# The first expert block's opening work placed in the nearest-keys attention's last section, its constant rows filled by group

## The chip, the cores and the metric

The kernel runs on one core of a Trainium2 chip. Its engines work side by side, each through its own queue in order: TensorE (PE; its weight loads are listed as PEld), VectorE (DVE), ScalarE (ACT), GpSimd (POOL) and SyncE (SP), which here issues every DMA. They are tied together by semaphores. The metric is the time of one execution in device microseconds; the median over the runs counts.

## The reference

A model of four layers over x of 4 batches, 1024 tokens and 128 features, each layer added to x after a layer norm: a nearest-keys attention, an expert block, a causal attention, and the expert block again with the same weights. The part at issue is the passage from the first layer to the second:

```python
def nearest(x):                       # x: layer-normed, heads of 16
    q, v = relu(x @ enc_q), relu(x @ enc_v)
    dist = sqrt((diff(q, window of 64 keys) ** 2 * metric).sum(-1) + 1e-8)
    infl = exp(-the 32 smallest dist); infl /= infl.sum() + 1e-8
    return (q * (infl @ v_near + hebbian(q))) @ decoder

def experts(x):                       # x: layer-normed
    q, k, v = x @ qw + qb, x @ kw + kb, x @ vw + vb     # 16 query heads, 4 key heads, of 8
    src = rmsnorm(x + softmax(q @ k.T / sqrt(8)) @ v @ ow + ob)
    return rmsnorm(src + mixture_of_8_experts(src))

x = x + nearest(layernorm(x))
x = x + experts(layernorm(x))
```

## The kernel before, in words

The program is a row of sections. At the end of a section every engine drains and reports, SP clears the semaphores and releases all engines at once (`end_section`, L140 to L158); nothing of a later section starts before that, unless it is written into the earlier one.

**Start.** SP issues all loads of the first layer (L1911) and every engine waits for them at a barrier.

**Window sections (nearest-keys attention).** One section per batch; three run in a loop, the last (batch 3) is written out with `more=False`. Each handles 8 tiles j of 128 tokens. PE: `distances(j+2)`, then `decode(j-1)` (L595, L597), `weights_T(j)` (L576), `context(j)` (L588). DVE: `nearness` (L670), `select` (four rounds of MAX8 and MATCH_REPLACE, L687 and L690, with `residual(j-2)`, L723, in the second round), `weights` (L698, writes `wsel`), `gather(j-1)` (L717, writes `gout`). POOL: `by_head`, then `summed` and `normalise` (L534). ACT: `influence(j+1)` (square root and exponential, L626, L629, each with a table load) and `transposed(j)` (L635). With `more=True`, tiles 4 to 7 also carry the next batch's layer norm and projections: moments on DVE at j = 4, centring and scaling on POOL at j = 6, turning and projection on PE at j = 6 ahead of `decode(5)`, their copies on ACT at j = 6 on both sides of `influence(7)`. With `more=False` they don't.

**First section of the first expert block.** For batch 0: the layer norm (DVE L179, L182, L1123; POOL L1042, L1038), turning into `f_zT` (PE L948, ACT L206), projections q, k and v (PE L952, L957, ACT L997, L1000; the values turned by PE L963 and copied by DVE L1127), and the splitting of q and k into three bf16 parts `high`, `middle`, `low` (ACT L1004 to L1011, and the differences, called rests, on DVE L1017 to L1029). SP issues the block's weight loads first (L1922), then writes the parts to DRAM (`parts_sync`, L1198, L1199), then reads them back as matmul operands, one group u of four query heads and one key head at a time (`operands_sync`, 18 DMAs a group, L1213, L1219); groups 0 to 2 here. The operands' constant rows are filled before that: ones in `k_op` by POOL, zeros in `q_op` by DVE (L1997, L2068), whole tensors in two instructions each. Then PE makes the scores of group 0 (L1240) and DVE takes their row maxima (L1255), 64 of each, before the section ends and the attention of batch 0 begins.

The lines of this chain in the code:

```python
sp.wait_ge(filled, len(f_fills))          # experts_block of SP, L1925
sp.wait_ge(blank, 2)
for u in range(F_KV - 1):
    operands_sync(sp, u)
...
pe.wait_ge(ld[0], 16 * SLOT_LOADS)        # experts_block of PE, ahead of the maxima
```

Of the kernel before, what the change touches and what calls it, by code (L numbers as in the profile page):

```python
# [19 lines left out]
P = 128  # L20
# [74 lines left out]
def program(nc, t, out):  # L95

    ctx = ExitStack()
    with ctx:
# [126 lines left out]

        actx = ExitStack()
# [3 lines left out]

        a_wq = load(asb("a_wq", [P, A_HEADS, A_DIM]), t["L0_attn_a_enc_q"].rearrange("n d e -> d n e"))
# [26 lines left out]
        kn = asb("kn", [P, WINDOW + T + WIDE - KEYS])  # L258
        qn = asb("qn", [P, T])
        mqq = asb("mqq", [P, T])  # L260
        qq = asb("qq", [P, T])
# [12 lines left out]
        spread = asb("spread", [P, NT * A_HEADS, A_DIM])  # L274
        heb = asb("heb", [P, T])
        AHEAD_A = 4
        FIRST = AHEAD_A - 1
        qblk = asb("qblk", [P, AHEAD_A, GROUPS, A_HEADS, GROUP])
        nblk = asb("nblk", [P, AHEAD_A, GROUPS, A_HEADS, GROUP])
# [232 lines left out]
        def windows_pool(pool, b, more):  # L512
# [24 lines left out]
            for j in range(NT):  # L537
# [83 lines left out]
        def windows_scalar(act, more):  # L621
# [38 lines left out]
        def windows_vector(dve, b, more):  # L660
# [65 lines left out]
            for j in range(NT):  # L726
# [49 lines left out]
        f_qw = fload(sb("f_qw", [P, P]), t["L0_ffn_qw"])  # L776
        KV = F_KV * F_DIM
        f_kvw = sb("f_kvw", [P, 2 * KV])
        fload(f_kvw[:, 0:KV], t["L0_ffn_kw"])
        fload(f_kvw[:, KV:], t["L0_ffn_vw"])  # L780
        f_qb = fload(sb("f_qb", [P, 1]), t["L0_ffn_qb"].rearrange("(p o) -> p o", o=1))
        f_kvb = sb("f_kvb", [2 * KV, 1])
        fload(f_kvb[0:KV, :], t["L0_ffn_kb"].rearrange("(p o) -> p o", o=1))
        fload(f_kvb[KV:, :], t["L0_ffn_vb"].rearrange("(p o) -> p o", o=1))
        FIRST_LOADS = len(f_loads)
# [5 lines left out]
        k_part = sb("k_part", [KV, 3, T], BF16)  # L791
        q_op = sb("q_op", [P, F_HEADS // 2, T], BF16)
        k_op = sb("k_op", [P, F_KV, T], BF16)
        v_next = sb("v_next", [P, NT, F_KV, F_DIM])
# [55 lines left out]
        f_fills = [(k_op[TILE - 32:TILE, :, :], 1.0), (k_op[2 * TILE - 32:, :, :], 1.0),  # L850
# [1405 lines left out]
```

## Time and profile before

| what | value |
|---|---|
| median of 3 runs | 3858.79 us (3858.19 to 3864.36) |
| the profiled execution's own time | 3862.85 us, its span 3861.1 us |
| PE busy | 3265.3 us (85%) |
| DVE busy | 2821.0 us (73%) |
| ACT busy | 1916.6 us (50%) |
| POOL busy | 974.6 us (25%) |
| DMA read and written | 53.1 MB, 14 GB/s over the span |

Busy shares are averages over sections with different limits, so they say little about one place. The page's table of 40 slices of 96.5 us each shows PE at 7 tenths in the seventh, 4 in the eighth and 8 in the ninth: in the eighth lies the passage from the last window section to the first expert section. Times in the rows are microseconds from the span's start. A bracket at a row's end gives how long its engine stood idle before it and who ended that.

### The profile page before, as it was taken

The page shows a single profiled execution, that of the slowest core. Times are in us where ns is not written, and L with a number is a line of the kernel's source. Part 1 is how long each engine was busy: PE and PEld are TensorE (multiplying, and loading weights), DVE is VectorE, ACT ScalarE, POOL GpSimd, SP SyncE. Part 2 cuts the span into 40 slices and gives each one's busy share as a digit, 9 for nine tenths or more (in the row PEclk, how much of TensorE's full clock was granted, in tenths as well). Part 3 has the DMA queues.
Part 4 walks back from the last instruction along what each step waited for, and adds up shares of the span by engine and source line. Part 5 has one row for each costly group of instructions (what it writes and reads, how often), then busy time and mean ns, then how long its engine had stood idle before and what let it go on. Part 6 is the DMA issues. An engine that isn't in the chain of part 4 may idle for free.

```text
span 3861.1 us, 67261 instructions
## 1 busy us (share of the span) xinstructions
PE 3265.3 (85%) x23994; PEld 1880.6 (49%) x23994; DVE 2821.0 (73%) x8213; ACT 1916.6 (50%) x3607; POOL 974.6 (25%) x938
## 2 busy tenths in 40 slices
PE   4777777489898898987999999999789898898987
PEld 3666667222225234255676767766422225234255
DVE  4877887688884876824787878878788885866723
ACT  2333332168784774852333333333178784765852
POOL 3545445110110200000454545555210110200000
PEclk7777777689999999998999999999799999999998
DMA  2010110100010000000000000000100010000000
GB/s 63 1 34 0 33 33 1 58 24 14 8 30 8 5 27 7 2 1 6 29 1 1 1 1 1 1 1 29 29 24 19 3 30 8 14 18 7 2 1 22
DMA packets 64943, 57.97 MB, mean 15 GB/s; under 512 B 14496, under 2 KB 48480, under 8 KB 64608
## 3 DMA queue, kind: packets, MB, share of 16 engines
q1 hardware_dynamic: 64608, 53.68, 5.3%
q8 instruction: 189, 3.10, 0.4%
q14 instruction: 146, 1.20, 0.1%
HBM read 40.94 MB, written 12.19 MB: 14 GB/s over the span
## 4 chain that ended last, share of the span: by engine, by line
PE 58%; DVE 24%; ACT 6%; issue 6%; POOL 2%; DMA 2%; SPq 1%; PEldq 0%; DVEq 0%; another core or an unknown queue 0%; ACTq 0%; PEld 0%; POOLq 0%
DVE mpart L1255 11%; PE ps L1322 8%; PE ps L1752 6%; PE ps L1453 6%; PE ps L1724 6%; PE ps L1464 6%; PE ps L1310 5%; PE ps L1240 5%; PE ps L1738 3%; DVE work L690 3%; ACT probs L1438 3%; PE ps L1637 3%; DVE best L687 2%; PE ps L564 2%; PE ps L588 2%
## 5 line engine op out<-in xcount | busy, mean ns | idle before, releaser
L1255 DVE TENSOR_REDUCE mpart<-ps 128x1 f32<-128x512 f32 x2048 | 1256.2, 682 | 156.5 <-PE ps L1240 144.6
L1438 ACT ACTIVATE probs<-ps 128x512 f32<-128x512 f32 x2048 | 1112.8, 597 | 428.4 <-PE ps L1310 382.7
L1322 PE MATMUL ps<-probs,v_aug 128*32 128x256 f32 x8192 | 665.7, 398 | 22.8 <-ACT attT L1430 13.4
L1240 PE MATMUL ps<-k_op,q_op 62*128 62x512 bf16 x2048 | 422.7, 409 | 156.3 <-DVE mpart L1255 135.4
L1310 PE MATMUL ps<-q_op,k_op 64*128 64x512 bf16 x2048 | 410.3, 396 | 72.2 <-SPq L150 26.2
L1777 ACT ACTIVATE c_p<-ps,c_shift 128x128 f32<-128x128 f32 (+7 forms) x256 | 189.6, 741 | 566.0 <-DVE c_shift L1817 565.8
L1502 DVE SCALAR_TENSOR_TENSOR src<-ps,wt,src 128x128 f32<-128x128 f32 x512 | 144.2, 345 | 419.1 <-PE ps L1464 419.1
L1880 POOL TENSOR_TENSOR c_p<-c_p,c_rec 128x128 f32<-128x128 f32 (+7 forms) x256 | 293.3, 1146 | 241.0 <-DVE c_rec L1824 240.3
L1310 PEld LDWEIGHTS ps<-q_op,k_op 64*128 64x128 bf16 x2048 | 99.4, 93 | 507.8 <-ACT probs L1438 402.5
L1752 PEld LDWEIGHTS ps<-c_pT,c_v 128*128 128x128 f32 x2304 | 286.4, 192 | 60.1 <-issue 58.4
L1322 PEld LDWEIGHTS ps<-probs,v_aug 128*32 128x32 f32 x8192 | 164.5, 108 | 294.5 <-issue 224.6
L1724 PE MATMUL ps<-qk 128*128 128x512 f32 (+3 forms) x768 | 294.9, 494 | 14.5 <-issue 10.3
L1752 PE MATMUL ps<-c_pT,c_v 128*128 128x128 f32 x2304 | 298.6, 275 | 1.5 <-DVE c_rT L1841 0.8
L1814 DVE TENSOR_REDUCE c_max<-ps 128x1 f32<-128x128 f32 (+7 forms) x256 | 193.4, 756 | 135.0 <-PE ps L1726 132.5
L1479 ACT ACTIVATE hT<-ps 128x1024 f32<-128x1024 f32 x128 | 131.0, 1024 | 299.7 <-PE ps L1453 299.6
L1240 PEld LDWEIGHTS ps<-k_op,q_op 62*128 62x128 bf16 x2048 | 100.3, 94 | 364.6 <-DVE mpart L1255 328.0
L1464 PEld LDWEIGHTS ps<-f_w,hT 128*128 128x128 f32 x2048 | 247.5, 192 | 57.4 <-issue 55.7
L1464 PE MATMUL ps<-f_w,hT 128*128 128x128 f32 x2048 | 248.0, 275 | 0.0
L1453 PE MATMUL ps<-srcT,f_w 128*128 128x512 f32 x512 | 244.4, 603 | 0.0
L1687 POOL TENSOR_TENSOR qk<-rot_c,rot_s 128x512 f32<-128x512 f32 x128 | 165.2, 1290 | 217.3 <-DVE rot_s L1678 181.5
L1738 PE MATMUL ps<-ident,c_p 128*128 128x128 f32 x1152 | 176.0, 276 | 18.3 <-DVE c_pT L1832 14.7
L635 ACT COPY wT<-ps 96x1024 f32<-96x1024 f32 x32 | 32.2, 1006 | 301.6 <-PE ps L576 301.6
(251 smaller groups left out, 4712.7 us busy)
## 6 DMA issues: line engine op xcount, KB each, us to landing
q_op<-q_dram SPq DMA_DIRECT2D x384, 32.0 KB
v_win<-v_dram SPq DMA_DIRECT2D x32, 320.0 KB, 7.2
q_dram<-q_part SPq DMA_DIRECT2D x24, 256.0 KB, 2.1
k_op<-k_dram SPq DMA_DIRECT2D x64, 48.0 KB
v_dram<-v_tok SPq DMA_DIRECT2D x4, 512.0 KB, 3.5
f_w<-in_L_ffn_w SPq DMA_DIRECT2D x2, 1024.0 KB
k_op<-k_dram SPq DMA_DIRECT2D x64, 32.0 KB
q_op<-sh SPq DMA_DIRECT2D x128, 4.0 KB, 1.7
```

The lines of the kernel that those rows point to most:

```text
L1240: pe.matmul(PS[:, MAX_AT + (i + r) % MAX_BANKS, :], q_op[rows, 2 * u + p, qt * P:(qt + 1) * P], k_op[rows, u, half * HALF:(half + 1) * HAL ...
L1255: dve.tensor_reduce(mpart[:, col:col + 1], PS[:, MAX_AT + (i + r) % MAX_BANKS, :], AX, ALU.max).then_inc(F["mxd"], 1)
L1310: pe.matmul(PS[:, (i + r) % SCORE_BANKS, :], k_op[rows, u, kt * P:(kt + 1) * P], q_op[rows, 2 * u + p, qh * HALF:(qh + 1) * HALF], start=T ...
L1322: ins = pe.matmul(PS[32 * h:32 * h + 32, 6, cols], v_aug[:, kt, u, :], probs[:, g % 2, h, cols], start=(kt == 0 and part == 0), stop=(kt = ...
L1438: act.activation(probs[:, g % 2, h, :], PS[:, i % SCORE_BANKS, :], ACT.Exp, scale=scale).then_inc(F["p"], 1)
L1453: ins = pe.matmul(PS[:, 2 * (i % 2) + f, :], f_w1[:, e, f * P:(f + 1) * P], srcT[:, c * HALF:(c + 1) * HALF], start=True, stop=True)
L1464: ins = pe.matmul(PS[:, 4 + i % 2, j * P:(j + 1) * P], hT[:, i % 2, f, j * P:(j + 1) * P], f_w2[:, e, f, :], start=(f == 0), stop=(f == FF ...
L1724: ins = pe.matmul(o, q, qk[:, h % 2, 1, a * P:e * P], start=True, stop=not diag)
L1738: ins = pe.transpose(PS[:, 4 + c, (kt - a) * P:(kt - a + 1) * P], c_p[:, n % DEPTH, kt * P:(kt + 1) * P], ident[:, :])
L1752: ins = pe.matmul(PS[:, 6, (i % 4) * P:(i % 4 + 1) * P], c_v[:, h % 2, kt, :], c_pT[:, n % 2, kt * P:(kt + 1) * P], start=(kt == 0), stop= ...
L1814: dve.tensor_reduce(c_max[:, k:k + 1], banks(2 * (n % 2), 2)[:, 0:(i + 1) * P], AX, ALU.max).then_inc(C["m0"], 1)
L1880: pool.tensor_tensor(p, p, c_rec[:, n % DEPTH:n % DEPTH + 1].to_broadcast([P, w]), ALU.mult).then_inc(C["pn"], 1)
```

## The change

- **Moments, root, scaling.** In the last window section DVE takes batch 0's moments at j = 4 (`norm_moments`), POOL the root at j = 5 (`mean_root_pool`) and the centring and scaling at j = 6 (`scaled_pool_window`).
- **Projections.** PE turns and projects at j = 6, ahead of `decode(5)`, into banks 0 to 3, which the distances no longer use; ACT copies `f_zT` ahead of `influence(7)` and q, k, v behind it.
- **Parts.** ACT makes `high` and `middle` at j = 7 ahead of `transposed(7)`; the rests are made by POOL (by DVE before) at j = 7 ahead of `normalise(7)`; DVE copies the values at j = 7 behind `gather(6)`. SP writes the parts to DRAM in that section.
- **First expert section.** What is left is the filling, the reading back of operands, the weight loads and the maxima. The constant rows are filled in eight instructions on each of DVE and POOL, and group u is read once its four are done. SP issues the weight loads behind the operands of groups 0 to 2 (before: ahead of the parts).
- **Start.** The six loads of projection weights and biases (L1922 before) are issued at the start of the program, behind the first two loads there.
- **Places.** Tensors that are dead by then (`nblk`, `kn`, `qq`, `mqq`, `spread`) are allocated where the parts will lie.

The diff, cut to its core (the tensors moved in the allocation, and the parameter `bank` handed through `piece_tensor`, `piece_scalar` and `piece_vector`, are left out):

```diff
@@ windows_pool
+                if not more and j == NT - 3:
+                    mean_root_pool(pool)
+                if not more and j == NT - 2:
+                    scaled_pool_window(pool, 0)
+                if not more and j == NT - 1:
+                    rests(pool)
                 if j < NT - 1:
                     summed(j)
                 normalise(j)
...
+        OPENING = [(("zt", 0), 0), (("zt", 1), 1), (("q", 0), 2), (("q", 1), 3), (("kv", 0), 0), (("kv", 1), 1), (("v", 0), 2)]
@@ windows_tensor
+                if not more and j == NT - 2:
+                    pe.wait_ge(A["near"], 2 * NT)
+                    for piece, bank in OPENING:
+                        piece_tensor(pe, piece, False, True, bank=bank)
...
                 if j >= 1:
                     decode(j - 1)
@@ windows_scalar
+                if not more and j == NT - 2:
+                    for piece, bank in OPENING[0:2]:
+                        piece_scalar(act, piece, False, True, bank=bank)
                 if j + 1 < NT:
                     influence(j + 1)
+                if not more and j == NT - 2:
+                    for piece, bank in OPENING[2:6]:
+                        piece_scalar(act, piece, False, True, bank=bank)
+                if not more and j == NT - 1:
+                    for piece in (("high", 0), ("high", 1), ("middle", 0), ("middle", 1)):
+                        piece_scalar(act, piece, False, True)
@@ windows_vector
-                if more and j == NT - 4:
+                if j == NT - 4:
                     for c in range(2):
-                        norm_moments(dve, b + 1, c)
+                        norm_moments(dve, b + 1 if more else 0, c)
+                if not more and j == NT - 1:
+                    piece_vector(dve, ("v", 0), 0, False, True, bank=2)
@@ constant rows
-        f_fills = [(k_op[TILE - 32:TILE, :, :], 1.0), (k_op[2 * TILE - 32:, :, :], 1.0),
+        f_fills = [(k_op[TILE * (r + 1) - 32:TILE * (r + 1), u, :], 1.0) for u in range(F_KV) for r in range(2)]
+        f_fills += [
@@ sync
-            with sp.Fori(0, B) as b:
+            with sp.Fori(0, B - 1) as b:
                 window_sync(sp)
                 end_section(sp, "sp", b + (NSEC_A + 1))
+            window_sync(sp)
+            parts_sync(sp)
+            end_section(sp, "sp", NSEC_A + B)
             def experts_block(first, ready):
-                for i, (dst, s) in enumerate(f_loads):
-                    if not ready or i >= FIRST_LOADS:
-                        sp.dma_start(dst, s).then_inc(weights_in if i < FIRST_LOADS else loaded, 16)
                 if not ready:
-                    parts_sync(sp)
-                    sp.wait_ge(filled, len(f_fills))
-                    sp.wait_ge(blank, 2)
                     for u in range(F_KV - 1):
+                        sp.wait_ge(filled, 2 * (u + 1))
+                        sp.wait_ge(blank, 2 * (u + 1))
                         operands_sync(sp, u)
+                for dst, s in f_loads:
+                    sp.dma_start(dst, s).then_inc(loaded, 16)
                 shift_sync(sp, 0, 0)
@@ vector, experts_block
-                    for piece in pieces(False, True):
-                        piece_vector(dve, piece, 0, False, True, first=True, spare=True)
-                        if piece == ("normed", 1):
-                            for r in range(2):
-                                dve.memset(q_op[TILE * (r + 1) - 32:TILE * (r + 1), :, :], 0.0).then_inc(blank, 1)
+                    for u in range(F_KV):
+                        for r in range(2):
+                            dve.memset(q_op[TILE * (r + 1) - 32:TILE * (r + 1), 2 * u:2 * u + 2, :], 0.0).then_inc(blank, 1)
                     dve.wait_ge(filled, len(f_fills))
-                    take_values(dve)
-                    rests(dve)
+                    take_values(dve, made=False)
```

PE's queue in the last window section, from tile 5's turning (`wn`) and context (`v_win`) to tile 6's turning, before:

```order
L576 MATMUL ps<-ident,wn 96x128 x8
L588 MATMUL ps<-wT,v_win 128x128 x8
L595 MATMUL ps<-a_dec,heb 128x128
L597 MATMUL ps<-a_dec,gout 128x128 x8
L576 MATMUL ps<-ident,wn 96x128 x8
```

and now:

```order
L594 MATMUL ps<-ident,wn 96x128 x8
L606 MATMUL ps<-wT,v_win 128x128 x8
L972 MATMUL ps<-ident,z 128x128 x8
L976 MATMUL ps<-f_zT,f_qw 128x512 x2
L981 MATMUL ps<-f_zT,f_kvw 64x512 x2
L987 MATMUL ps<-ident,kvf 128x64 x8
L613 MATMUL ps<-a_dec,heb 128x128
L615 MATMUL ps<-a_dec,gout 128x128 x8
L594 MATMUL ps<-ident,wn 96x128 x8
```

Four groups of matmuls, each of which reads what ACT copied from the one before, stand between `context(5)` and `decode(5)` (the `a_dec` rows).

SP's queue in the first expert section, which opens with the weight loads, before (from the last of these on; the parts' two rows come three times):

```order
L1922 DMA lower<-in_c_lower 128x512
L1198 DMA q_dram<-q_part 128x1024
L1199 DMA k_dram<-k_part 32x1024
...
L1213 DMA q_op<-q_dram 8x2x1024 x6
L1219 DMA k_op<-k_dram 24x1x1024 x2
L1213 DMA q_op<-q_dram 8x2x1024 x4
```


and now (the ISA row clears the semaphores and so opens the section):

```order
L1217 DMA q_dram<-q_part 128x1024
L1218 DMA k_dram<-k_part 32x1024
L150 ISA
L1232 DMA q_op<-q_dram 8x2x1024 x6
L1238 DMA k_op<-k_dram 24x1x1024 x2
L1232 DMA q_op<-q_dram 8x2x1024 x4
```

The writing of the parts now stands ahead of the section's opening, and the reading of the operands is the first thing behind it.

POOL's queue at the end of the last window section, from the last row of `summed(6)` on, before:

```order
L524 TENSOR_TENSOR wrec<-wsum,eps 128x8
L534 TENSOR_TENSOR wn<-wsel,wrec 128x8x80 x2
L1042 TENSOR_SCALAR rstd<-mv 128x8
L1038 TENSOR_TENSOR rstd<-rstd,eps 128x8
L1997 MEMSET k_op 32x4096 x2
```

and now:

```order
L534 TENSOR_TENSOR wrec<-wsum,eps 128x8
L544 TENSOR_TENSOR wn<-wsel,wrec 128x8x80
L1041 TENSOR_TENSOR q_rest<-qf,q_part 128x1024
L1045 TENSOR_TENSOR k_rest<-kvf,k_part 32x1024
L1049 TENSOR_TENSOR q_part<-q_rest,q_part 128x1024
L1053 TENSOR_TENSOR k_part<-k_rest,k_part 32x1024
L544 TENSOR_TENSOR wn<-wsel,wrec 128x8x80
L2014 MEMSET k_op 32x1024 x8
```

The four rests stand between the normalising of tile 6 and that of tile 7.

## Rows read from the trace of the kernel before

**Rows 1.** Chain that ended last, first expert section: start us, us, what.
```profile
700.32 0.87 DVE stats L179 x4
702.59 0.25 POOL rstd L1042
711.84 0.70 ACT qf L997
712.58 1.95 PE ps L957 x4
715.29 0.72 PE ps L963 x8
...
720.74 1.22 DVE k_part L1029
724.23 0.29 SPq L1213
...
731.99 2.20 DMA k_op<-k_dram
734.23 0.65 PE ps L1240 x2
```

**Rows 2.** Timeline, first expert section: start us, us, engine line op out<-in [idle before <-releaser].
```profile
706.81 7.07 POOL L1997 MEMSET k_op<- 32x4096 bf16 x2 [2.23 <-DVE z L1123]
712.04 3.47 DVE L2068 MEMSET q_op<- 32x4096 uint32 x1 [0.91 <-issue]
```

**Rows 3.** Timeline, same section: the last weight load's issue, and the maxima's second step.
```profile
711.54 0.43 SPq L1922 DMA_DIRECT2D lower<-in_c_lower  x1
735.62 0.61 PE L1240 MATMUL ps<-k_op,q_op 62*128 62x512 bf16 x2 [0.78 <-DVE mpart L1255]
```

**Rows 4.** Timeline, last window section, tiles 6 and 7.
```profile
656.58 0.89 DVE L670 SCALAR_TENSOR_TENSOR near<-ps,other 128x320 f32<-128x320 f32 x2 [4.73 <-PE ps L566]
671.03 0.79 PE L595 MATMUL ps<-a_dec,heb 128*128 128x128 f32 x2 [7.70 <-DVE gout L717]
675.18 0.29 DVE L723 TENSOR_TENSOR x<-ps,x 128x128 f32<-128x128 f32 x1 [1.38 <-PE ps L597]
683.99 0.82 DVE L698 SCALAR_TENSOR_TENSOR wsel<-work,infl 128x640 f32<-128x640 f32 x1
691.27 1.39 PE L576 MATMUL ps<-ident,wn 128*96 128x128 f32 x8
```

**Rows 5.** Timeline, third window section (next batch's work beside it), tile 6.
```profile
492.59 0.89 DVE L670 SCALAR_TENSOR_TENSOR near<-ps,other 128x320 f32<-128x320 f32 x2 [3.88 <-PE ps L566]
499.25 1.04 PE L216 MATMUL ps<-ident,z 128*128 128x128 f32 x8
504.41 0.74 ACT L629 ACTIVATE infl<-dist 128x640 f32<-128x640 f32 x1
```

**Rows 6.** Stretches: us, PE, PEld, DVE, ACT, POOL busy (x), PEclk, DMA, GB/s.
```profile
503.00:508.00 5.00, 0.00 (x0) 0.00 (x0) 3.77 (x23) 4.37 (x6) 1.80 (x1) 0.97 0.00 0
671.00:675.20 4.20, 4.11 (x18) 3.91 (x18) 2.82 (x25) 0.00 (x0) 3.56 (x9) 0.53 0.02 6
```

**Rows 7.** One line on POOL, the rests: duration ns min/median/max, first and last start.
```profile
L1017 POOL TENSOR_TENSOR q_rest<-qf,q_part x6: 2123/2124/2129, 835.5 to 3355.1; 128x1024 f32<-128x1024 f32 x6
```

**Rows 8.** Timeline of the causal attention, and one line on DVE.
```profile
2668.85 1.68 POOL L1880 TENSOR_TENSOR c_p<-c_p,c_rec 128x896 f32<-128x896 f32 x1 [2.39 <-DVE c_rec L1824]
2669.31 2.29 DVE L1029 TENSOR_TENSOR k_part<-k_rest,k_part 32x1024 bf16<-32x1024 f32 x1
...
L1029 DVE TENSOR_TENSOR k_part<-k_rest,k_part x2: 1211/1748/2286, 720.7 to 2669.3; 32x1024 bf16<-32x1024 f32 x2
```

**Rows 9.** Timeline of SP at the program's start.
```profile
8.21 1.52 SPq L1911 DMA_DIRECT2D a_wv<-in_L_attn_a_enc_v  x1
9.77 1.55 SPq L1911 DMA_DIRECT2D a_w<-in_L_attn_a_metric_w  x1
...
13.23 0.43 SPq L1911 DMA_DIRECT2D a_base<-in_L_attn_a_base_metric  x1
```

More of the change, by code:

```diff
@@ L221, in program @@
         ln_eps, rms_eps, dist_eps, one, minus_half, minus_one = (eps_tiles[:, i:i + 1] for i in range(6))
+        KV = F_KV * F_DIM
+        f_qw = load(sb("f_qw", [P, P]), t["L0_ffn_qw"])
+        f_kvw = sb("f_kvw", [P, 2 * KV])
+        load(f_kvw[:, 0:KV], t["L0_ffn_kw"])
+        load(f_kvw[:, KV:], t["L0_ffn_vw"])
+        f_qb = load(sb("f_qb", [P, 1]), t["L0_ffn_qb"].rearrange("(p o) -> p o", o=1))
+        f_kvb = sb("f_kvb", [2 * KV, 1])
+        load(f_kvb[0:KV, :], t["L0_ffn_kb"].rearrange("(p o) -> p o", o=1))
+        load(f_kvb[KV:, :], t["L0_ffn_vb"].rearrange("(p o) -> p o", o=1))
         actx = ExitStack()
@@ L229, in asb @@
             return actx.enter_context(nc.sbuf_tensor(name, shape, dt))
+        AHEAD_A = 4
+        nblk = asb("nblk", [P, AHEAD_A, GROUPS, A_HEADS, GROUP])
+        kn = asb("kn", [P, WINDOW + T + WIDE - KEYS])
+        qq = asb("qq", [P, T])
+        mqq = asb("mqq", [P, T])
+        spread = asb("spread", [P, NT * A_HEADS, A_DIM])
         a_wq = load(asb("a_wq", [P, A_HEADS, A_DIM]), t["L0_attn_a_enc_q"].rearrange("n d e -> d n e"))
@@ L903, in program, with piece_tensor @@
         SPLIT = ("mix", "q", "kv", "v")
-        def piece_tensor(pe, piece, tail, more, spare=False, half=None):
+        def piece_tensor(pe, piece, tail, more, spare=False, half=None, bank=None):
             kind, c = piece
-            bank = bank_of(piece, spare)
+            bank = bank_of(piece, spare) if bank is None else bank
             s = slice(c * HALF, (c + 1) * HALF)
@@ L1092, in biased_pool, with piece_vector @@
                                ALU.add).then_inc(F["zob"], 1)
-        def piece_vector(dve, piece, b, tail, more, first=False, spare=False):
+        def piece_vector(dve, piece, b, tail, more, spare=False, bank=None):
             kind, c = piece
-            bank = bank_of(piece, spare)
+            bank = bank_of(piece, spare) if bank is None else bank
             tiles = range(4 * c, 4 * c + 4)
@@ L1118, in piece_vector @@
                 tied(dve)
-            elif kind == "normed" and first:
-                if c == 0:
-                    dve.wait_ge(ln_rs, 1)
-                for j in tiles:
-                    dve.tensor_scalar(z[:, j, :], x_tile(b, j), mv[:, j, 0:1], rstd[:, j:j + 1],
-                                      ALU.subtract, ALU.mult).then_inc(ln_z, 1)
             elif kind == "v":
@@ L1131, in piece_vector, with take_values @@
                 gate_vector(dve, c, bank)
-        def take_values(eng, before=0):
-            eng.wait_ge(F["vn"], 1)
+        def take_values(eng, before=0, made=True):
+            if made:
+                eng.wait_ge(F["vn"], 1)
             if before:
@@ L1931, in experts_block @@
                     operands_loaded(sp)
[L1932 removed]
+                sp.wait_ge(loaded, 16 * len(f_loads))
                 sp.wait_ge(F["shl"], 16 * SHIFT_LOADS)
@@ L1990, in experts_block @@
             def experts_block(first, ready):
-                if not ready:
-                    mean_root_pool(pool)
-                    pool.wait_ge(ln_z, NT)
                 for i, (dst, value) in enumerate(f_fills[-2:] if ready else f_fills):
@@ L2128, in experts_block @@
             def experts_block(first, ready):
-                if not ready:
-                    for piece in pieces(False, True):
-                        piece_scalar(act, piece, False, True, spare=True)
                 end_section(act, "act", first)
```

27 lines of the change are left out of this document (3 added, 24 removed).

## The prediction

> **What bounds the kernel now.** The page's table of slices comes first: PE falls to 4 tenths in the eighth slice (675.7 to 772.2 us) between 7 and 8 in its neighbours, so the passage between the two layers is worth reading apart. The chain that ended last comes next, for that passage alone. From the opening at 700.32 to the first maxima matmul at 734.23, 33.9 us, it is one string in which each engine works alone: moments and root, turning, projections, rests on DVE, the writing of the parts, and from 724.23 the reading of group 0 [rows 1]. What follows, 64 row maxima on DVE, the change doesn't touch. The timelines of the last window section come third, to see who has room there. Tile 7's distances, not DVE, set the pace up to 656.58, where DVE had stood idle for 4.73 us; PE then idles for 7.70 us before `decode(5)` at 671.03, and DVE waits for its end for 1.38 us before `residual(5)` at 675.18 [rows 4]. The third window section, which carries the same kind of work at the same tile, shows where that work falls [rows 5].
>
> **First expert section: what goes.** Before, SP began to read group 0 at 724.23, 23.9 us after the opening, and PE started 10.0 us later (18 issues, the last landing) [rows 1]. Now SP waits for only the first two fills of each engine. POOL's two whole fills took 7.07 us [rows 2]; a quarter of each makes 0.9 us, two of them 1.8. DVE's row shows 3.47 us behind 0.91 us of idle time with nothing to wait for, so one fill takes 4.38 from start to start; it comes twice, alike [rows 2]. Either the idle time belongs to the filling and shrinks with it (1.10 a quarter, two of them 2.2), or it stands before each (0.91 + 0.87 = 1.78, two of them 3.6), or it goes (1.74, and POOL's 1.8 is last). I take the first and some 0.1 for the semaphore: reading starts 2.3 us after the opening, and the maxima at 12.3. Saved: 33.9 - 12.3 = 21.6 us. DVE must end eight fills and the copy of the values (8 x 1.10 + 0.3 = 9.1) before its first maximum at 13.0, so that is covered; at 1.78 it ends at 14.5 where the maxima would begin at 14.3, another 0.3 us. Bounds: 20.0 to 22.0 saved.
>
> The Trainium skill (VectorE: DVE Perf Modes, section on zero memsets issued as uint32) says that a memset takes one cycle per element whatever its type. By that rule the time is all proportional to the elements, as in the first reading, and the sum would stand; a fixed 0.91 each would make it 1.3 to 1.6 us worse.
>
> The weight loads now stand behind three groups: 3 x 8.1 us of issuing (724.23 to 732.3 was one), so they begin 26.6 us after the opening. Before, they ended at 711.54 + 0.43 [rows 3], 11.5 after it, and moved while the chain ran. From the opening to the end of the maxima there are 12.3 + 64 x 0.69 = 56 us (0.69 from the page's mean of 682 ns and a step's gap), so even twice the old 11.5 fits. Price nothing; if that cover is gone, a microsecond for each one over.
>
> **Last window section: what comes.** DVE's sixteen moments take 2.3 us (700.32 to 702.59) [rows 1]. They stand behind `gather(3)` at j = 4, ahead of the 4.73 us wait that tile 7's distances end [rows 4]: nothing. POOL's root, scaling and the fold behind them use its idle time, as they do in the third section.
>
> PE is where it costs. There the turning of z came 6.66 us after `near(7)` (499.25 against 492.59) and `influence(7)` ended at 505.15, 12.56 after it [rows 5]. The last section's `near(7)` is at 656.58 [rows 4], so turning starts at 663.2, inside PE's idle time, and ACT is free for q at 669.1. Two copies of 0.70 make 670.5; keys, values and the turning of v took 712.58 to 716.01, 3.4 us [rows 1], to 674.0 with the hand-overs. Queued behind on PE are `decode(5)`, the turning of tile 6 and `context(6)`. `decode(5)` starts at 674.0 instead of 671.03 [rows 4], 2.9 us late, and DVE's `residual(5)`, already waiting, stands for that long, with three rounds of select and `wsel` behind it. This holds at half clock. PE's granted clock was 0.97 in the idle 5 us of the third section and 0.53 during `decode(5)` [rows 6]; 0.5 is 1.2 GHz and 1.0 is 2.4. With the new matmuls PE idles less there than in either section and may still be granted 2.4 GHz, when keys and `decode(5)` go about twice as fast and the wait shrinks to some 0.2. Bounds 0 to 3.5; I take 2.9, since the same place ran at the lower level before.
>
> The rests on POOL are four rows of 2.12 us [rows 7], from about 681 (behind `decode(5)`, tile 6's turning, copy and the first cast, about 1 us each by estimate) to 690; ACT's casts fit between. Behind them stands `normalise(7)`, 1.3 us. Its reader, tile 7's turning on PE, came at 691.27, bound by `decode(6)` [rows 4], and will be about 3 us later by DVE's delay: covered, with 2 to 3 us of room. Without it, up to 1 us. The parts land before 694, 8 us ahead of the section's end.
>
> In those 9 us DVE does the last rounds and `wsel`, at 683.99 + 2.9 [rows 4], which reads two tensors from SBUF. A DVE row of that kind took 2.29 us instead of 1.21 when it began during a POOL row: POOL's ended at 2668.85 + 1.68 = 2670.53 and DVE's 1.07 later [rows 8], as if it had run only from there. So `wsel` waits out the POOL row it meets, 0 to 2.1 us. I take the middle, 1.0.
>
> The Trainium skill (SBUF — State Buffer, section Who interferes with whom) has this as a rule: a DVE instruction with two SBUF inputs contends with a GpSimd instruction that reads SBUF, and the one issued first keeps the other out. The trace agrees (1.07 us more); by the rule the whole window is 0 to 2.1, and without it the sum would be 1.0 better.
>
> **Start.** Six more loads in SP's string at the start, where every engine waits. A load costs 0.43 us and a gap; two beside them stood at 1.52 and 1.55 us [rows 9], 2.2 us more in all than 0.43, waiting for the large load of x to drain. If the six fill that wait, 2.8 - 2.2 = 0.6 us is added, if not, 2.8. Neither row is nearer; I take 1.7.
>
> **Sum.** 1.7 + 2.9 + 1.0 - 21.6 = -16.0 us on the profiled execution's 3862.85, which lies 4.06 above the median of the runs: 3846.8 there, 3842.8 in the median. All terms at their good ends: 0.6 + 0 + 0 - 22.0 = -21.4, or 3837.4. All at their bad ends: 2.8 + 3.5 + 2.1 + 1.0 - 20.0 = -10.6, or 3848.2.
>
> **Rivals.**
> A. PE keeps its upper clock through the opening's matmuls, and DVE doesn't wait: 1.7 + 0.2 + 1.0 - 21.6 = -18.7, 3840.1. For: more work on PE in its idle stretch, with 0.97 granted after like work [rows 6]. Against: 0.5 came before the next `decode(5)` there.
> B. The small costs add up (fixed idle before each fill, `wsel` out for a full POOL row, rests late, all six loads paid): 3848.2.
> C. No difference: the weight loads, now last in SP's queue, hold the section's end. They begin at 26.6 and would have to land 20 - 12 = 8 us or more after the maxima's end at 56, which is 37 us for what was issued within 11.5 before, so this needs three times the old time. At 8 late: -8.0, 3850.8; at 16: no gain.
> D. Slower: nothing of the moved string is hidden, because PE, ACT, POOL and DVE each hold the next one's work in their queues. The string was 19.4 us from the root to the last rest (702.59 to 721.96) [rows 1], on POOL the four rests are 8.5 instead of 4.9 us, and `influence(7)`, 4.1 us, stands in the middle of it: 27.1. Then 1.7 + 27.1 - 21.6 = +7.2, 3866.0. It decides from a lengthening of 19.9 us on. Against it: 7.70 and 4.73 us of idle time on just those queues [rows 4], and the third section, where ACT was through `influence(7)` 12.56 us after `near(7)` with like work beside it [rows 5].
>
> **How the numbers follow.** Forecast 0.60, A 0.18, B 0.13, C 0.05, D 0.04. 0.2%, about what a measurement of this kernel can tell from no change, is 7.7 us, so faster means below 3851.1: forecast, A and nearly all of B, 0.88; same 0.08 (C, the edge of B); slower 0.04. Range: from 3837.4 to 3848.2 by the terms; the runs before spread over 6.2 us, so 2.4 below and 3.8 above: 3835 to 3852. It leaves out D and part of C.
>
> **What would show it.** In the profile after: SP's first operand read 2 to 4 us behind the opening of the first expert section and the first maxima matmul 12 to 14 behind it; fills of DVE 1.1 us from start to start; the values' turning on PE ending near 674 of this trace's time plus the start's delay, `decode(5)` right behind it, and DVE's idle time before `residual(5)` near 4.3 instead of 1.38; `wsel(7)` longer than 0.83 us or its neighbours delayed; that section 3 to 5 us longer; the first matmul of the program 0.6 to 2.8 later. The prediction is wrong if the operand read starts later than 5 us, if the window section grows by over 6, or if the time between the maxima's end and the attention's first matmul grows, since then the weight loads are last.

## The result, and the profile after

The median fell from 3858.49 us (6 executions) to 3845.39 us (6, from 3840.69 to 3848.98): a ratio of 0.9962, 95% interval 0.9944 to 0.9980. Two later measurements of the same pair gave 0.9955 (0.9940 to 0.9971) and 0.9965 (0.9950 to 0.9981). Over all 18 timed executions after and the 41 of before timed beside them the means differ by 14.6 us, with an interval of 2.9 to either side. The forecast was 16.0 us.

The profiled execution of after has a span of 3846.6 us (before: 3861.1). The passage to read is the first expert section, in the chain that ended last (start us, us, what), beside [rows 1]:

```profile
700.50 13.22 DMA k_dram<-k_part
713.71 0.08 SPq L150
...
714.13 0.91 DVE q_op L2083
...
715.31 0.92 DVE q_op L2083
716.31 0.28 SPq L1232
...
724.02 2.20 DMA k_op<-k_dram
726.27 0.65 PE ps L1259 x2
726.92 0.69 DVE mpart L1274
```

L150 is SP's clearing of the semaphores, which opens the section. From it to the first maxima matmul there are now 726.27 - 713.71 = 12.56 us; before, the clearing stood at 699.96 and that matmul at 734.23 [rows 1], 34.27 us. Saved: 21.7. The whole section, from clearing to clearing, went from 84.78 to 63.17 us.

The first line invites a misreading: it looks as if the writing of the parts to DRAM had held the window section open for 13.22 us. SP's waits say otherwise (who waited for whom: us in total, times, longest):

```profile
SPq L147 <- DVEq L153: 12.4, 1, 12.4
...
SPq L150 <- DMA k_dram<-k_part: 0.2, 1, 0.2
```

SP, which issued that write, then stood at the section's end until DVE reported, for 12.4 us; the list of DMA issues gives such a write 1.9 us in the median. DVE's last instruction, `residual(7)`, ended the section as before. A DMA in the chain with many times its usual length was here SP's own idle time.

What the change cost is in the last window section. Its timeline after, beside [rows 4] (start us, us, engine line op, and in brackets the idle time ahead and who ended it):

```profile
665.69 0.89 DVE L701 SCALAR_TENSOR_TENSOR near<-ps,other 128x320 f32<-128x320 f32 x2 [3.12 <-PE ps L584]
...
672.39 1.04 PE L972 MATMUL ps<-ident,z 128*128 128x128 f32 x8
...
679.50 2.36 PE L981 MATMUL ps<-f_zT,f_kvw 128*64 128x512 f32 x4 [3.36 <-ACT qf L1021]
682.63 1.12 PE L987 MATMUL ps<-ident,kvf 64*128 64x64 f32 x8 [0.77 <-ACT kvf L1024]
683.67 0.79 PE L613 MATMUL ps<-a_dec,heb 128*128 128x128 f32 x2
684.26 3.59 PE L615 MATMUL ps<-a_dec,gout 128*128 128x128 f32 x16
...
687.89 0.29 DVE L754 TENSOR_TENSOR x<-ps,x 128x128 f32<-128x128 f32 x1 [4.98 <-PE ps L615]
...
695.32 2.12 POOL L1049 TENSOR_TENSOR q_part<-q_rest,q_part 128x1024 bf16<-128x1024 f32 x1
696.70 1.42 DVE L729 SCALAR_TENSOR_TENSOR wsel<-work,infl 128x640 f32<-128x640 f32 x1
697.58 2.51 POOL L1053 TENSOR_TENSOR k_part<-k_rest,k_part 32x1024 bf16<-32x1024 f32 x1
698.15 0.82 DVE L737 TENSOR_REDUCE wsum<-wsel 128x8 f32<-128x640 f32 x1
699.01 1.11 DVE L739 TENSOR_SCALAR wsum<-wsum 128x8 f32<-128x8 f32 x1
```

`decode(5)` (L613, L615) follows the turning of the values without a gap, so DVE's `residual(5)` waits 4.98 us instead of 1.38. Then `wsel(7)` meets a row of the rests on POOL (1.42 us instead of 0.82), and the small L739, a TENSOR_SCALAR on eight elements a partition, takes 1.11 us where the same instruction took 0.17 before. The TENSOR_REDUCE between them, which reads one tensor, was not held: it takes 0.82 us as before, though a POOL row runs beside it.

### The profile page after: what moved, and what is told of

Read it like the earlier page. It is cut to its first block, busy times and chain, and to the rows that moved or that the text cites. A ratio compares the mean times of both kernels' runs of the same rounds, so it can differ in the third digit from the quotient of the medians.

```text
span 3846.6 us, 67270 instructions
## 1 busy us (share of the span) xinstructions
PE 3259.3 (85%) x23994; PEld 1880.9 (49%) x23994; DVE 2815.9 (73%) x8207; ACT 1916.1 (50%) x3607; POOL 988.0 (26%) x952
## 4 chain that ended last, share of the span: by engine, by line
PE 58%; DVE 24%; issue 6%; ACT 6%; POOL 2%; DMA 2%; SPq 1%; PEldq 0%; DVEq 0%; another core or an unknown queue 0%; ACTq 0%; PEld 0%; POOLq 0%
DVE mpart L1274 11%; PE ps L1341 9%; PE ps L1771 6%; PE ps L1472 6%; PE ps L1743 6%; PE ps L1483 6%; PE ps L1329 5%; PE ps L1259 5%; PE ps L1757 3%; DVE work L721 3%; PE ps L1656 3%; ACT probs L1457 2%; DVE best L718 2%; PE ps L582 1%; PE ps L606 1%
## 5 line engine op out<-in xcount | busy, mean ns | idle before, releaser
L1743 PE MATMUL ps<-qk 128*128 128x512 f32 (+3 forms) x768 | 294.4, 493 | 14.6 <-issue 10.5
```

What stands on the lines that cost most here:

```text
L1743: ins = pe.matmul(o, q, qk[:, h % 2, 1, a * P:e * P], start=True, stop=not diag)
```

## Two theories on the rest of the difference

The profiled execution of after does not lose or win in these two sections alone. From clearing to clearing (us):

| execution | setup | windows 0, 1, 2 | window 3 | first expert section | all that follows |
|---|---|---|---|---|---|
| before | 53.91 | 163.18, 163.61, 160.53 | 158.73 | 84.78 | 3076.4 |
| before, again | 52.98 | 162.68, 163.59, 164.03 | 158.53 | 86.54 | 3074.7 |
| after | 53.74 | 165.67, 166.99, 164.19 | 163.12 | 63.17 | 3069.7 |
| after, again | 53.84 | 161.49, 161.27, 163.69 | 162.18 | 63.35 | 3070.4 |
| after, third | 54.81 | 164.28, 163.58, 163.92 | 163.24 | 63.22 | 3076.1 |

The three looped window sections took 9.5 us more, with the code of their work unchanged, and what follows 6.7 us less. Theory 1: that is scatter from one execution to the next, and the change acts only at the start and in the two sections that it edits. Theory 2: the moved tensors (the change places five of them elsewhere) changed the time of sections with no other edit. Both kernels were profiled again, and the moved places were put alone into the kernel before.

**The kernel before, again.**

> The kernel before, unchanged, for a second profile. In the changed kernel's profile the three looped window sections, whose instructions are the same, lasted 165.7, 167.0 and 164.2 us instead of 163.2, 163.6 and 160.5. Theory 1 (PE's granted clock falls differently from one execution to the next): this second profile of the same program has at least one of the three sections off by over 2 us from 163.2, 163.6 and 160.5, with the difference in the distances' matmuls. Theory 2 (the moved tensors slow these sections): all three within 0.5 us of 163.2, 163.6 and 160.5. First expert section 84.8 us in both.

Measured: 3863.01 us (3856.66 to 3868.40), ratio 1.0003 (0.9994 to 1.0013).

**The change, again.**

> The changed kernel, for a second profile and more timed rounds. Theory 1 (clock lottery): the looped window sections differ by over 2 us from 165.7, 167.0 and 164.2 in at least one, and their sum may fall on either side of the kernel before. Theory 2 (moved tensors): all three within 0.5 us of those. Both: first expert section 63 us, last window section about 3.5 to 5 us longer than in the kernel before from tile 7's first DVE row on; time 0.3 to 0.5% below before.

Measured: 3843.49 us, ratio 0.9955 (0.9940 to 0.9971). Its looped windows sum to 486.45 us, below those of before (487.32), where the first profile had 496.85.

**The places alone.**

```diff
@@ the kernel before, allocation only
+        f_qw = sb("f_qw", [P, P])
+        f_kvw = sb("f_kvw", [P, 2 * KV])
...
+        nblk = asb("nblk", [P, AHEAD_A, GROUPS, A_HEADS, GROUP])
+        kn = asb("kn", [P, WINDOW + T + WIDE - KEYS])
...
-        kn = asb("kn", [P, WINDOW + T + WIDE - KEYS])
```

> The kernel before with only the allocation changed as in the change (nblk, kn, qq, mqq, spread, v_next and the projection weights' places); no instruction moves. Theory 2 (moved tensors cost time): the looped window sections sum to 495 to 500 us instead of 487.3, time 8 to 12 us above before. Theory 1 (clock lottery): time within 0.15% of before over the rounds, section lengths scattered as in the unchanged kernels.

Measured: 3861.91 us, ratio 0.9996 (0.9986 to 1.0007); looped windows 489.52, what follows 3074.7. The 495 to 500 us and the 8 to 12 us of theory 2 didn't come: it falls as the reason for the 9.5 us. How much the scatter makes, and through which rows, shows one stretch of the first window section, in which DVE waits for tile 3's distances. First the kernel before, then the change in its second profile (stretch: us, PE, PEld, DVE, ACT, POOL busy, PEclk, DMA share, GB/s):

```profile
93.00:98.00 5.00, 5.00 (x27) 4.95 (x26) 0.22 (x1) 0.00 (x0) 4.28 (x10) 0.50 0.00 2
```

```profile
93.00:98.00 5.00, 5.00 (x45) 4.99 (x45) 1.44 (x2) 0.00 (x0) 4.35 (x9) 0.91 0.00 2
```

The same stretch of the program, with PE busy for the whole of it in both, and a granted clock of 0.50 (1.2 GHz) in the one and 0.91 (mostly 2.4) in the other: 27 against 45 matmul instructions. DVE's wait for tile 3 was 6.75 us in the first and 3.31 in the second. In the first profile of after it was 6.75 again, so this follows the execution and not the kernel. The same section, with the code of its work unchanged, differs by up to 6.6 us from one profile to another (the second window section took 160.37 to 166.99 us over all profiles); a difference of that size in one profile is no finding.

The clock at tile 3 isn't the whole of it. The three longest looped sections (165.67 and 166.99 in the first profile of after, 166.81 in the places alone) are long through another wait, which ends with ACT's copy `qT` for the next batch. In the second window section, first the kernel before, again, then the first profile of after:

```profile
344.18 1.22 DVE L409 TENSOR_REDUCE sums<-qT 128x1 f32<-128x1024 f32 x1 [1.31 <-ACT qT L373]
```

```profile
351.34 1.22 DVE L419 TENSOR_REDUCE sums<-qT 128x1 f32<-128x1024 f32 x1 [7.49 <-ACT qT L383]
```

A wait of 6.4 to 7.5 us at this place came in six of the 36 looped sections with the moved places and in none of the six of the kernel before. That is too few to tell whether the places have a part in it; the time with the places alone shows no cost.

## The parts of the change, undone and done otherwise

The last window section is compared from the start of `near(7)` to the start of `residual(7)`, DVE's first instruction behind the wait for tile 7's distances and its last. In between lie `residual(5)`, `wsel(7)` and `residual(6)`; from `residual(5)` to `wsel(7)` there were 8.80 to 8.82 us in every profile, so all that differs is in three pieces (us; "row behind it" is the TENSOR_SCALAR on `wsum`):

| execution | near(7) to residual(5) | wsel(7) to residual(6) | residual(6) to residual(7) | whole | wait before residual(5) | wsel(7) | row behind it |
|---|---|---|---|---|---|---|---|
| before | 18.60 | 7.53 | 7.92 | 42.86 | 1.38 | 0.82 | 0.17 |
| before, again | 18.69 | 7.53 | 8.09 | 43.12 | 1.47 | 0.82 | 0.17 |
| places alone | 18.69 | 7.52 | 8.00 | 43.03 | 1.47 | 0.83 | 0.17 |
| after | 22.20 | 8.66 | 7.61 | 47.28 | 4.98 | 1.42 | 1.11 |
| after, third | 22.15 | 8.64 | 7.61 | 47.21 | 4.93 | 1.42 | 1.12 |
| after, again | 19.50 | 9.72 | 8.24 | 46.27 | 2.28 | 2.08 | 1.11 |
| whole fills | 19.62 | 9.62 | 8.35 | 46.40 | 2.39 | 1.97 | 1.12 |
| loads at the end | 27.49 | 9.07 | 8.45 | 53.81 | 10.26 | 1.42 | 1.12 |
| decode first | 18.30 | 10.32 | 8.36 | 45.79 | 1.08 | 2.67 | 1.12 |
| decode first, again | 18.12 | 8.47 | 7.99 | 43.39 | 0.90 | 0.83 | 1.12 |
| rests on DVE | 22.13 | 7.52 | 7.92 | 46.38 | 4.91 | 0.83 | 0.17 |
| rests on DVE, again | 19.54 | 7.52 | 7.66 | 43.53 | 2.32 | 0.82 | 0.17 |
| both | 18.25 | 7.52 | 8.12 | 42.70 | 1.03 | 0.83 | 0.17 |
| both, again | 18.37 | 7.52 | 7.99 | 42.69 | 1.15 | 0.82 | 0.17 |

**The fills whole, as before, instead of by group.**

```diff
-        f_fills = [(k_op[TILE * (r + 1) - 32:TILE * (r + 1), u, :], 1.0) for u in range(F_KV) for r in range(2)]
+        f_fills = [(k_op[TILE * (r + 1) - 32:TILE * (r + 1), :, :], 1.0) for r in range(2)]
...
-                        sp.wait_ge(filled, 2 * (u + 1))
-                        sp.wait_ge(blank, 2 * (u + 1))
+                        sp.wait_ge(filled, 2)
+                        sp.wait_ge(blank, 2)
...
-                            dve.memset(q_op[TILE * (r + 1) - 32:TILE * (r + 1), 2 * u:2 * u + 2, :], 0.0).then_inc(blank, 1)
+                        dve.memset(q_op[TILE * (r + 1) - 32:TILE * (r + 1), :, :], 0.0).then_inc(blank, 1)
```

> The changed kernel with the constant rows filled as before, two instructions on each engine over all groups, and SP waiting for both. Theory (a fill costs by its elements, 4.38 us a whole one): the first operand read starts 8.8 to 9.0 us after the section's opening instead of 2.5, and the first maxima matmul 18.8 to 19.0 us after it instead of 12.5, so the grouping is worth 6.3 us and the first expert section lasts 69.5 us instead of 63.2. Rival (the read is bound by something else): 12.5 and 63.2 as in the changed kernel.

Measured: the first expert section took 69.80 us, 6.6 more than the 63.17 with fills by group; the one timed execution 3854.71 us (the kernel before, once beside it and beside the other versions measured once: 3869.26). One execution says little on a time; the sections say more. Its DVE fills, and for comparison those of the change (the first fence is the whole fills, the second the change):

```profile
709.64 3.47 DVE L2082 MEMSET q_op<- 32x4096 uint32 x1 [1.51 <-SPq L150]
714.02 3.47 DVE L2082 MEMSET q_op<- 32x4096 uint32 x1 [0.91 <-issue]
```

```profile
714.13 0.91 DVE L2083 MEMSET q_op<- 32x1024 uint32 x1 [0.87 <-SPq L150]
715.31 0.91 DVE L2083 MEMSET q_op<- 32x1024 uint32 x1 [0.27 <-issue]
```

From start to start a whole fill takes 4.38 us and a quarter 1.18: the idle time that the row shows with nothing to wait for shrinks with the fill, so it belongs to it. Of the 21.6 us saved, grouping is 6.6, and by difference some 15 come from the norm, projections and parts being gone from the section.

**`decode(5)` ahead of the keys and values.** PE stood idle for 3.36 us ahead of the keys (L981 above) until ACT, behind `influence(7)`, had copied q. Here `decode(5)` goes into that time.

```diff
@@ windows_tensor
-                    for piece, bank in OPENING:
+                    for piece, bank in OPENING[0:4]:
                         piece_tensor(pe, piece, False, True, bank=bank)
...
                     decode(j - 1)
+                if not more and j == NT - 2:
+                    for piece, bank in OPENING[4:]:
+                        piece_tensor(pe, piece, False, True, bank=bank)
```

> The changed kernel with decode(5) ahead of the key and value matmuls on PE, the rests still on POOL. Theory (DVE's wait comes from PE's queue): DVE's wait before residual(5) falls from 4.98 to 1.2 to 1.7 us; the last section from tile 7's first DVE row to the end gets shorter by 2 to 3.6 us from 48.1; wsel(7) still meets a POOL row, since the rests don't move. Rival (the wait has another source, ACT's influence or POOL's folds): it stays above 4.

Measured once: 3843.32 us. The wait before `residual(5)` is 1.08 us, less than before the change, and yet the stretch is only 1.5 us shorter than in the first profile of after (expected: 2 to 3.6), since `wsel(7)` now takes 2.67 us. POOL and DVE at that place, from this kernel's timeline:

```profile
684.48 2.11 POOL L1048 TENSOR_TENSOR k_rest<-kvf,k_part 32x1024 f32<-32x1024 f32 x1
684.60 2.67 DVE L732 SCALAR_TENSOR_TENSOR wsel<-work,infl 128x640 f32<-128x640 f32 x1
686.73 2.52 POOL L1052 TENSOR_TENSOR q_part<-q_rest,q_part 128x1024 bf16<-128x1024 f32 x1
688.16 1.12 DVE L742 TENSOR_SCALAR wsum<-wsum 128x8 f32<-128x8 f32 x1
```

`wsel` began 0.12 us behind POOL's row and ended 0.68 us after it (684.48 + 2.11 = 686.59; 684.60 + 2.67 = 687.27), as in [rows 8]: it stood for nearly the whole row. POOL's next row took 2.52 us instead of 2.12.

**The rests on DVE again**, in the idle time that it has behind `gather(6)` and behind `residual(6)`.

```diff
@@ windows_pool
-                if not more and j == NT - 1:
-                    rests(pool)
@@ windows_vector
                     piece_vector(dve, ("v", 0), 0, False, True, bank=2)
+                    rest(dve, 0)
+                    rest(dve, 1)
...
             residual(NT - 2)
+            if not more:
+                rest(dve, 2)
+                rest(dve, 3)
             gather(NT - 1)
```

> The changed kernel with the rests made by DVE in its waits of the tail, in place of POOL; PE's order stays. Theory (POOL's reads keep DVE out): wsel(7) falls from 1.42 to 0.82 us, the tensor_scalar behind last_sums from 1.11 to 0.17, the section from tile 7's first DVE row to the end from 48.1 to 46 to 47; DVE's wait before residual(5) stays near 5. Rival (these rows are slow for another reason): they stay above 1.2 and 0.9.

Measured once: 3850.45 us. `wsel(7)` and the row behind it are back at 0.83 and 0.17 us, and the wait for `decode(5)` stays (4.91). The four rests cost no time there: `residual(6)` waits 1.52 us instead of 3.57, and its distance to `residual(7)` is 7.92 us, as in the kernel before.

**Both edits.** They are the two above in one kernel, with no other line changed.

> The changed kernel with two edits: PE does decode(5) ahead of the key and value matmuls, and DVE makes the four rests in its gaps of the section's tail in place of POOL. By the sum: DVE's wait before residual(5) falls from 4.98 to about 1.4 us (-3.6), wsel(7) from 1.42 to 0.82 and the small tensor_scalar behind it from 1.11 to 0.17 (-1.5), so the last window section from tile 7's first DVE row to its end is 43 to 45 us instead of 48.1, as in the kernel before (43.7); time 3 to 5 us below the changed kernel. The rival (the tail is bound by ACT and POOL, not by DVE's wait): 47 us or more, no gain.

Measured: 3833.23 us (3830.02 to 3843.05), ratio 0.9937 (0.9921 to 0.9952). The stretch is as long as before the change (42.70 against 42.86 us), with the first expert section at 63.16. The median is 10.3 us below the change timed with it, twice the 3 to 5 that were expected. DVE in that stretch:

```profile
677.15 0.29 DVE L755 TENSOR_TENSOR x<-ps,x 128x128 f32<-128x128 f32 x1 [1.03 <-PE ps L613]
685.96 0.83 DVE L730 SCALAR_TENSOR_TENSOR wsel<-work,infl 128x640 f32<-128x640 f32 x1
...
687.67 0.17 DVE L740 TENSOR_SCALAR wsum<-wsum 128x8 f32<-128x8 f32 x1
...
693.48 0.29 DVE L755 TENSOR_TENSOR x<-ps,x 128x128 f32<-128x128 f32 x1 [1.52 <-PE ps L613]
```

So all that the change cost in the last window section comes from these two places.

**The six loads at the end of the start's string**, instead of near its front.

```diff
@@ start
-        f_qw = load(sb("f_qw", [P, P]), t["L0_ffn_qw"])
+        f_qw = sb("f_qw", [P, P])
...
             load(hebb_v[rows, cols], t["L0_attn_a_hebb_V"][h])
+        load(f_qw[:, :], t["L0_ffn_qw"])
+        load(f_kvw[:, 0:KV], t["L0_ffn_kw"])
...
+        load(f_kvb[KV:, :], t["L0_ffn_vb"].rearrange("(p o) -> p o", o=1))
```

> The changed kernel with the six moved loads issued last of the start's loads instead of third. Theory (in third place they are issued while the large load of x drains, which made the two loads behind it wait in the kernel before): in last place they cost their full 0.47 us each, the program's first matmul comes at 26.5 to 27.2 us instead of 24.67 (24.16 in the kernel before). Rival (the loads cost 0.5 us in any place): 24.5 to 25.

Measured once: 3851.26 us. Two rows of SP and the program's first matmul in the change, then the same three in this kernel:

```profile
10.65 0.58 SPq L1930 DMA_DIRECT2D a_wv<-in_L_attn_a_enc_v  x1
11.28 0.58 SPq L1930 DMA_DIRECT2D a_w<-in_L_attn_a_metric_w  x1
...
24.67 0.76 PE L311 MATMUL ps<-hebb_v,hebb_u 32*128 32x128 f32 x2 [24.67 <-SPq L138]
```

```profile
7.90 1.52 SPq L1932 DMA_DIRECT2D a_wv<-in_L_attn_a_enc_v  x1
9.46 1.56 SPq L1932 DMA_DIRECT2D a_w<-in_L_attn_a_metric_w  x1
...
26.62 0.76 PE L313 MATMUL ps<-hebb_v,hebb_u 32*128 32x128 f32 x2 [26.62 <-SPq L138]
```

With the six loads ahead of them, the two that took 1.52 and 1.55 us before [rows 9] take 0.58 each; with the six behind, they take the old time and the first matmul comes 1.95 us later than in the change. The six loads filled most of a wait that was there anyway: at 0.43 us and a gap each they are 2.8 us of issuing, and the two loads behind them take 1.9 us less. What that wait is, the runs don't show. The prediction put it to the large load of x, yet the six, issued in the same time, took no more than 0.43 us each.

The same profile shows something unasked. Tile 7's distances ran at the upper clock (granted 1.00 from 654 us on; 0.50 in the first profile of after) and `near(7)` came with an idle time of 0.26 us instead of 3.12; `residual(5)` then waited 10.26 us. PE turned z only 11.2 us behind `near(7)` (6.5 to 6.9 in all other profiles with this work), since it stood behind `context(5)`, which hangs on tile 5's and not on tile 7's work. The section took 165.25 us from clearing to clearing. The 4.4 us of the table are thus a price at the usual position of `near(7)`; where DVE is ahead, the wait before `residual(5)` is longer without the section being longer by as much.

**The two single edits, timed.** What a single edit is worth was still open: the costs could be separate (theory P), or each edit alone could be eaten by the other cost (theory Q; `wsel(7)` at 2.67 us spoke for it). The change and the three versions were timed side by side; their code is that shown above.

> The change unchanged, as the measure for the three beside it. Expected from the runs so far: 3843 to 3846 us. Read from it: the time from near(7) to the end of the last window section (48.1 us in one profile, 46.9 in another, 43.7 in the kernel before) and the waits of DVE before residual(5) and wsel(7).

Measured: 3847.67 us (3833.47 to 3854.07), ratio 0.9965 (0.9950 to 0.9981).

> decode(5) on PE between the projection of q and those of the keys and values; the rests stay on POOL. Theory P, the two costs are separate (DVE's wait for decode(5), and the POOL rows that wsel(7) and the row behind it meet): 2 to 3 us below the change, and the pair of both edits is the sum of the two. Theory Q, each edit alone is eaten by the other cost: DVE comes 2 to 3 us earlier to wsel(7) and meets the same POOL rows that much longer, so this one is within 1.5 us of the change and only both edits together give 4 us or more. In the profile: wsel(7) by P 0.8 to 2.1 us as before, by Q longer (the one look so far showed 2.67).

Measured: 3836.86 us, ratio 0.9943 (0.9929 to 0.9956). In the profile `wsel(7)` takes 0.83 us this time, and POOL's row, not DVE's, was held. From this kernel's timeline:

```profile
682.96 0.83 DVE L732 SCALAR_TENSOR_TENSOR wsel<-work,infl 128x640 f32<-128x640 f32 x1
683.03 2.72 POOL L1048 TENSOR_TENSOR k_rest<-kvf,k_part 32x1024 f32<-32x1024 f32 x1
```

> The rests on DVE in its idle time behind gather(6) and residual(6); decode(5) stays behind the opening's matmuls. Theory P: 1.0 to 2.3 us below the change (wsel(7) 0.83 and the row behind it 0.17 instead of 1.4 to 2.1 and 1.11). Theory Q: within 1 us of the change, since the rests, now behind decode(5)'s delay, hold back gather(7) or the section's end by what is saved.

Measured: 3838.80 us, ratio 0.9948 (0.9935 to 0.9962).

> Both edits. Against the kernel before: ratio near 0.994 as measured once (0.9937), some 7 us below the change at most. The last window section as long as before the change within 1 us from near(7) to its end (43.5 in the one profile, 43.7 in the kernel before). Theory P: the gain over the change is the sum of the two single edits; theory Q: it is 2 us or more above their sum.

Measured: 3836.53 us, ratio 0.9945 (0.9929 to 0.9960).

In the table the costs are separate, as P has it: the first column falls to its old value where `decode(5)` is moved (18.1 to 18.4), whoever makes the rests, and the second where the rests are moved (7.52), wherever `decode(5)` stands. What Q describes is in one row (decode first: 10.32), and by chance of the moment: in its second profile `wsel` came 0.07 us ahead of POOL's row and not 0.12 behind one. P's sum is not borne out in the times, nor is Q's: the two edits alone gained 10.8 and 8.9 us on the median beside them, both together 11.1. The profiles hold no more than 4.6 us for them (47.28 less 42.70, the loads at the end left aside), and the median beside them came from executions 20 us apart. Over all executions the pair is 8.4 us faster than the change (12 against 18, interval 4.0 to either side), which contains the 4.6. Faster than both kernels it is; which of the three versions is fastest, and whether their gain over the change is more than the 4.6 us that were seen, stays open.

## Why the prediction came out as it did

**First expert section: 21.6 forecast, 21.7 measured.** Reading began 2.60 us behind the clearing; forecast 2.3 behind DVE's first row of before, which stood 0.36 behind its clearing, 2.66. The fills came 1.18 us from start to start, nearest to the first of the three readings of DVE's idle time (1.10); by the second they would have been 1.78. DVE's first maximum waited 3.28 us for PE, so the eight fills were covered.

**Last window section: 3.9 forecast (2.9 and 1.0), 4.4 measured in the first profile and 3.4 in the second.** Two parts of this were sized wrongly.

- *The wait for `decode(5)`.* Forecast +2.9 at half clock, measured +3.6 (4.98 less 1.38) and, in the third profile, +3.5. `decode(5)` began at 683.67, 17.98 behind `near(7)`; forecast 17.4 (674.0 less 656.58). Rival A's case happened as well, in the second profile, +0.9 (2.28 less 1.38) instead of its 0.2: at the upper clock too PE stood for 3.36 us ahead of the keys until ACT had copied q, which a faster PE doesn't shorten. The granted clock in the two, stretches of 3 us around `decode(5)`; after first, its second profile below (stretch: us, PE, PEld, DVE, ACT, POOL busy, PEclk, DMA share, GB/s):

```profile
676.00:679.00 3.00, 0.14 (x1) 0.00 (x0) 2.97 (x21) 2.97 (x5) 0.00 (x0) 1.00 0.00 0
679.00:682.00 3.00, 2.36 (x4) 0.47 (x4) 3.00 (x18) 1.23 (x3) 2.51 (x7) 0.81 0.01 3
682.00:685.00 3.00, 2.37 (x14) 2.26 (x15) 0.91 (x9) 0.57 (x1) 2.75 (x4) 0.50 0.00 0
```

```profile
665.00:668.00 3.00, 0.95 (x3) 0.12 (x1) 2.96 (x26) 2.96 (x4) 0.00 (x0) 1.00 0.00 0
668.00:671.00 3.00, 1.69 (x4) 0.47 (x4) 3.00 (x12) 1.84 (x4) 1.96 (x4) 1.00 0.01 3
671.00:674.00 3.00, 2.23 (x21) 1.92 (x21) 1.69 (x16) 0.78 (x2) 2.59 (x6) 1.00 0.00 0
```

  In both PE had little to do while ACT worked on `influence(7)` (0.14 and 0.95 us of 3); the clock fell to 0.50 in the one and stayed at 1.00 in the other, and `decode(5)`'s longer part took 3.59 us in the one and 1.95 in the other. To give A the smaller chance from a single profile of before was no more than a guess: of the seven profiles with this order on PE (the change three times, the whole fills, the rests on DVE twice, the loads at the end) three had the wait near 2.3 us, three near 4.9, and the last 10.26.

- *The lock between POOL and DVE.* Forecast 1.0 for `wsel(7)`; it was 0.60, 1.26 and, in the third profile, 0.60. What the step left out is the TENSOR_SCALAR two rows later: +0.94 in every profile with the rests on POOL. The two together make 1.5 to 2.2 us, of which DVE's wait before `residual(6)` gave some back (3.57 instead of 4.30 us in the first profile). I had looked for instructions with two inputs from SBUF only. The Trainium skill (SBUF — State Buffer, section Who interferes with whom) counts tensor_scalar among those that can take the shared ports where their operands allow it, and says that whoever issues first keeps the other out for the whole instruction. The traces agree with both: L739 took 1.11 us beside POOL's rows and 0.17 with the rests on DVE, and POOL's row took 2.72 instead of 2.11 us where `wsel` was first. By that rule the row could have been priced ahead, from its place in DVE's queue.

**Start: 1.7 forecast, 0.5 measured in the first pair of profiles** (24.67 less 24.16). That pair flatters it: the load of `ident`, which the change doesn't touch, took 5.58 us to issue in the one and 5.21 in the other. Over all profiles the first matmul came at 23.66 to 24.16 (three without the six loads near the front, mean 23.89) and at 24.60 to 25.07 (ten with them, mean 24.79), 0.9 us later. The term was mis-sized: of the two readings the low one (0.6) is the nearer, as the loads fill most of the wait.

**Sum.** 0.5 + 4.4 - 21.7 = -16.8 us by the sections of the first profile (with 0.9 for the start: -16.4); forecast -16.0; measured -14.6 in the means, with an interval of 2.9. The errors had both signs: the start 0.8 us less (0.9 against 1.7), the window section 0.5 more. That the sum is nearer than its terms is luck. That the medians (3845.39, 3843.49, 3847.67) lie 0.7 to 4.9 above the forecast 3842.8 says nothing more about the steps, as the scatter of the unchanged sections is larger.

**The rivals.** B's conditions came true in part only (2.2 us, as much as a full POOL row, in one profile, though over two DVE rows; not the fixed idle time, not all six loads paid). C falls: the weight loads were issued from 740.27 on, the last at 747.92, and the maxima went on to 771.4. From there to the attention's first matmul it took 5.64 us, in the kernel before 5.60, so the loads held nothing up. D falls: the moved string stayed hidden, with 18.0 us from `near(7)` to `decode(5)`, and DVE late by 3.6 us, not by 27.

## What to carry to other kernels

A chain that runs from engine to engine can be nearly free in a section where each of the engines has idle time, as here, but look at the one instruction of the old work that now stands behind the new in each queue: its delay, and what reads it, is a price that the idle times don't show, and here one swap of order removed it. Helpers given to POOL were paid by DVE rows that met them, even a row of 0.17 us, so list DVE's next rows and not only the large ones. And before a section of one profile is called slower or faster, read the same section in a second profile of the same kernel.

## What the runs showed of the hardware that was not expected

- A TENSOR_SCALAR on 128 x 8 elements waited for a POOL row to end: 1.11 us instead of 0.17, in all seven profiles with the rests on POOL, while the TENSOR_REDUCE ahead of it kept its 0.82. The exclusion goes both ways: POOL rows of 2.12 us took 2.51 and 2.72 us when a DVE row was first.
- In the same 5 us of the program, with PE busy throughout, the granted clock was 0.50 in one execution and 0.91 in another, and DVE waited 6.75 and 3.31 us for the same distances. The second window section, its code unchanged, took 160.4 to 167.0 us over the profiles; how much of that is the clock isn't worked out.
- A DVE fill of 1024 uint32 takes 1.18 us from start to start and one of 4096 takes 4.38, some 0.11 us fixed and 1.04 ns an element (worked out from the two). Their rows show 0.91 and 3.47 and put the rest down as idle time with nothing to wait for.
- Two loads near the start took 1.52 and 1.55 us to issue, and 0.58 each with six more ahead of them. The six, at 0.43 us each, moved the program's first matmul by 0.9 us in the mean, and at the end of the string by 2.7 (26.62 against 23.89).
